# Division and store of the last attention unit moved into the output projection, exact path moved ahead of self-attention, tile-wise score waits, reciprocals on 128x16 tiles

**Profile.** The page is one execution under the profiler, slowest core; times in us unless marked ns, Lnnn a source line. Parts: engine busy times, 40 slices in busy tenths (PEclk is TensorE's granted clock), DMA queues, the critical chain, the costliest instruction groups (busy, mean ns, idle before and its releaser), DMA issues. The chain is left out here.

```text
span 1970.2 us, 34474 instructions
## 1 busy us (share of the span) xinstructions
PE 1772.9 (90%) x13008; PEld 1069.4 (54%) x13008; DVE 1369.1 (69%) x1371; ACT 1091.5 (55%) x1368; POOL 144.2 (7%) x106
## 2 busy tenths in 40 slices
PE   6999699999999999999966888799999999999586
PEld 5888666666666666666624776233333333333463
DVE  5444256666666666666655553599999999999575
ACT  4444255555555555555533222688888888888132
POOL 0000111111111111111101110000000000000000
PEclk9999899999999999999987998799999999999787
DMA  6666201111111111111226422502202202200411
GB/s 231 201 192 197 95 11 60 44 60 43 59 43 59 43 59 43 59 43 59 86 65 207 162 86 107 187 7 97 93 7 97 93 7 97 93 12 7 156 47 60
DMA packets 90191, 166.25 MB, mean 84 GB/s; under 512 B 9744, under 2 KB 43024, under 8 KB 86992
## 3 DMA queue, kind: packets, MB, share of 16 engines
q1 hardware_dynamic: 90064, 164.55, 24.8%
HBM read 109.87 MB, written 54.66 MB: 84 GB/s over the span
## 5 line engine op out<-in xcount | busy, mean ns | idle before, releaser
L1437 ACT ACTIVATE d_p<-d_sc 128x1024 f32<-128x1024 f32 x512 | 497.1, 1023 | 96.7 <-PE d_sc L1351 92.4
L1462 DVE TENSOR_TENSOR d_acc<-d_acc,d_p 128x2048 f32<-128x2048 f32 x192 | 440.0, 2292 | 16.5 <-ACT d_p L1437 7.8
L456 ACT ACTIVATE probs<-sc_ps 128x1024 f32<-128x1024 f32 x256 | 248.6, 1022 | 108.7 <-PE sc_ps L358 89.0
L1364 PE MATMUL d_ops<-d_p,d_v 128*32 128x512 f32 x2048 | 274.3, 608 | 11.9 <-DVE d_o L1467 11.8
L369 PE MATMUL o_ps<-probs,qkv 128*64 128x512 f32 x1024 | 247.7, 605 | 0.0
L551 DVE TENSOR_TENSOR pacc<-pacc,probs 128x1024 f32<-128x1024 f32 x192 | 225.9, 1219 | 13.0 <-ACT probs L456 13.0
L331 PE MATMUL m_ps<-w_hi,xnT_hi 128*128 128x384 f32 x512 | 180.3, 352 | 23.4 <-DVE klo L536 8.9
L439 ACT ACTIVATE sq<-m_ps 128x256 f32<-128x256 f32 x128 | 49.3, 385 | 238.6 <-PE m_ps L333 238.6
L332 PE MATMUL m_ps<-w_lo,xnT_hi 128*128 128x384 f32 x512 | 173.8, 339 | 0.0
L333 PE MATMUL m_ps<-w_hi,xnT_lo 128*128 128x384 f32 x512 | 173.7, 339 | 0.0
L515 DVE TENSOR_REDUCE ss<-sq 128x8 f32<-128x512 f32 x64 | 43.8, 684 | 178.1 <-ACT qkv L440 178.1
(11 more groups left out here) (184 smaller groups left out, 2775.2 us busy)
## 6 DMA issues: line engine op xcount, KB each, us to landing
mask_sb<-mask SPq DMA_DIRECT2D x32, 512.0 KB, 4.6
wo_raw<-ctxT SPq DMA_DIRECT2D x9, 1024.0 KB, 6.4
k_dram<-c_khi SPq DMA_DIRECT2D x32, 256.0 KB, 2.9
k_dram<-c_klo SPq DMA_DIRECT2D x32, 256.0 KB, 3.0
v_dram<-c_wraw SPq DMA_DIRECT2D x32, 256.0 KB, 2.7
r_bc<-rsum_dram SPq DMA_DIRECT2D x32, 256.0 KB, 3.9
attnT_dram<-o_sb SPq DMA_DIRECT2D x16, 512.0 KB, 3.0
boraw<-attnT_dram SPq DMA_DIRECT2D x8, 1024.0 KB, 8.5
```

The lines of the kernel that those rows point to most:

```text
L456: act.activation(probs[j % 2][f][:], sc_ps[f][:], ACT.Exp, scale=DH ** -0.5).then_inc(s_pr, 1)
L1364: last = pe.matmul(o_ps[32 * h:32 * h + 32, :], v_sb[par][:, j, 32 * h:32 * h + 32], probs[s % NP][:, h * HALF:(h + 1) * HALF], start=(j = ...
L1437: act.activation(probs[s % NP][:, pair * 2 * HALF:(pair + 1) * 2 * HALF], sc_ps[group(par, s, pair) % NS][:], ACT.Exp, scale=DK ** -0.5).t ...
L1462: dve.tensor_tensor(acc[f][:], acc[f][:], probs[s % NP][:], ALU.add).then_inc(s_acc, 1)
```

**Timings so far.**

| stretch of the span, us | what runs | length | PE busy | DVE busy | ACT busy | PE clock |
|---|---|---|---|---|---|---|
| 0 to 225 | context, first layernorm | 225.00 | 202.59 | 99.16 | 92.56 | 0.98 |
| 225 to 260 | into self-attention | 35.00 | 23.61 | 11.24 | 11.12 | 0.83, then 0.77 |
| 260 to 988 | self-attention, units 0 to 14 | 728.00 | 716.61 | 492.16 | 384.41 | 1.00 |
| 988 to 1019 | self-attention, last unit | 31.00 | 27.78 | 23.24 | 15.47 | 1.00 |
| 1019 to 1049.4 | between it and the projection's first matmul | 30.40 | 0.00 | 10.93 | 7.13 | 0.51 |
| 1049.4 to 1190 | output projection, first part | 140.60 | 124.94 | 79.50 | 31.40 | 0.92 |
| 1300 to 1800 | cross-attention | 500.00 | 470.83 | 473.42 | 428.99 | 1.00 |

**Task.**

```python
B, N, D, L = 2, 1024, 512, 2048          # batch, tokens, width, context tokens
def self_attention(x):                   # 16 heads of 64
    q, k, v = heads(x @ Wq.T), heads(x @ Wk.T), heads(x @ Wv.T)
    q, k = l2norm(q) * q_scale, l2norm(k) * k_scale
    a = softmax(q @ k.T * 64 ** -0.5)
    return merge(a @ v) @ Wo.T + bo
def cross_attention(y, ctx):             # 16 heads of 32
    a = where(mask == 0, -1e9, heads(y @ w_q.T) / 32 ** 0.5 @ heads(ctx @ w_k.T).T)
    return merge(softmax(a) @ heads(ctx @ w_v.T)) @ w_o.T
def feed_forward(z):                     # 64 units, 16 hidden values each
    s = z @ Win + bin_
    g = (relu(s[..., None] * W1 + b1) * W2).sum(-1) + b2
    return g @ Wout + bout
x = x + self_attention(layernorm(x))
x = x + cross_attention(layernorm(x), ctx)
x = x + feed_forward(layernorm(x))
```

**Modification.** It does four things. The two blocks of the exact path run ahead of the normal self-attention and write to an array of their own; the projection picks one of the two arrays by the flag. During the last self-attention unit the projection's weights are split and its first chunk of attention outputs (batch 0) is loaded and half split; the last unit (batch 1) is divided and stored within the projection, and the clearing of semaphores and the barrier come behind the projection. In both attentions the sums are copied out of PSUM, rearranged through DRAM into a 128x16 tile, inverted there, written back and read spread out; the division follows later in the next unit or half, and only cross-attention's last half still inverts a 128x512 tile. In cross-attention each pair of heads waits for its own score slot and releases its own exponential. The split of the cross output weights moves from the projection to the end of cross-attention, and the mask tiles of a unit are requested ahead of the sums.

```diff
-        attnT_dram = scratch("attnT_dram", (B, PAIRS, P, N))
+        attnT_dram = scratch("attnT_dram", (2, B, PAIRS, P, N))
+        sum1_dram = scratch("sum1_dram", (B, PAIRS, 2, N))
         rsum1_dram = scratch("rsum1_dram", (B, PAIRS, 2, N))
...
+        exact_inputs(nc, sem, xnT_hi, xnT_lo, wqkv, qk_scale, gq_dram, gk_dram, gv_dram, ident, flag)
+        exact_attention(
+            nc, sem, "exact_s_", flag, PAIRS, 2, DH, DH, TT, DH ** -0.5,
+            lambda b, g, h, f, t: [(t[:], gq_dram[b, g, h * DH:(h + 1) * DH, f * HALF:(f + 1) * HALF])],
+            lambda b, g, h, j, t: [(t[:], gk_dram[b, g, h * DH:(h + 1) * DH, bass.ds(j * P, P)])],
+            lambda b, g, h, j: gv_dram[b, g, bass.ds(j * P, P), h * DH:(h + 1) * DH],
+            None,
+            lambda b, g, h, f: attnT_dram[1, b, g, h * DH:(h + 1) * DH, f * HALF:(f + 1) * HALF],
+            None, ones)
+
...
             @block.sync
             def _(sp):
+                def few(dram, p, b):
+
+                    return dram[b, p].rearrange("h t -> (h t)").rearrange("(q v) -> q v", q=P)
+
                 def spread(u, p, b):
 
                     sp.wait_ge(s_dsb, u + 1)
                     for h in range(2):
                         for f in range(NH):
                             r = 32 * (2 * f + h)
-                            sp.dma_start(rsum1_dram[b, p, h:h + 1, f * HALF:(f + 1) * HALF],
-                                         rden_sb[r:r + 1, :]).then_inc(s_dst, 16)
+                            sp.dma_start(sum1_dram[b, p, h:h + 1, f * HALF:(f + 1) * HALF],
+                                         den_sb[r:r + 1, :]).then_inc(s_dst, 16)
                     sp.wait_ge(s_dst, 64 * (u + 1))
+                    sp.dma_start(few_sums[:], few(sum1_dram, p, b)).then_inc(s_few, 16)
+                    sp.wait_ge(s_inv, u + 1)
+                    sp.dma_start(few(rsum1_dram, p, b), few_inverse[:]).then_inc(s_ist, 16)
+                    sp.wait_ge(s_ist, 16 * u + 16)
                     if not (isinstance(u, int) and u == 0):
                         sp.wait_ge(s_quot, u)
                     for h in range(2):
 
                 def store(u, p, b):
                     sp.wait_ge(s_quot, u + 1)
-                    sp.dma_start(attnT_dram[b, p], o_sb[:]).then_inc(s_ost, 16)
...
                 def body(p, first, last):
                     u = 2 * p
+                    load_mask(u + 1, 0)
                     spread(u, p, 0)
-                    load_mask(u + 1, 0)
                     store(u, p, 0)
                     load_mask(u + 1, 1)
                     if not last:
                         sp.wait_ge(s_whi, p + 2)
                         sp.wait_ge(s_wlo, p + 2)
                         load_next(p)
-                    spread(u + 1, p, 1)
                     if not last:
                         load_mask(u + 2, 0)
-                    store(u + 1, p, 1)
-                    if not last:
+                    if last:
+                        load_first()
+                    else:
+                        spread(u + 1, p, 1)
+                        store(u + 1, p, 1)
                         load_mask(u + 2, 1)
+
+                def load_first():
+
+                    source = sp.value_load(flag, min_val=0, max_val=1)
+                    sp.wait_ge(s_wolo, WO_PARTS)
+                    sp.wait_ge(s_ost, 16 * (2 * PAIRS - 1))
+                    for k in range(2):
+                        sp.dma_start(first_part(wo_raw, k), output_tokens(attnT_dram, source, 0, k)).then_inc(s_first[k], 16)
 
                 def load_next(p):
...
-                sp.wait_ge(s_ost, 16 * 2 * PAIRS)
-                sp.wait_ge(s_dst, 64 * 2 * PAIRS)
+                for k in range(2):
+                    sp.wait_ge(s_first[k], 16)
+                sp.wait_ge(s_dst, 64 * (2 * PAIRS - 1))
                 sp.wait_ge(s_wraw, 32 * (PAIRS + 1))
                 sp.wait_ge(s_wo, 16)
...
                                     act.wait_ge(s_proj, 8 * (u + 2))
                                     act.wait_ge(s_lo, 4 * (u + 2))
                                     split_weights_high(act, p + 1)
+                            elif j < 1 + WO_PARTS:
+                                act.wait_ge(s_wo, 16)
+                                act.activation(wo_part(wo_parts[0], j - 1), wo_part(wo_raw, j - 1), ACT.Copy).then_inc(s_wohi, 1)
                         if nxt:
                             exps(u + 1, 1 - b, 0)
+                        else:
+                            act.wait_ge(s_first[0], 16)
+                            act.activation(first_part(o_parts[0], 0), first_part(wo_raw, 0), ACT.Copy).then_inc(s_ohi, 1)
                         collect(u, b, f0)
                         if not last:
                             keep(u + 2, b, 0)
...
-                def invert_sums(u, first=False):
+                def collect_sums(u, first=False, last=False):
                     dve.wait_ge(s_den, u + 1)
                     if not first:
                         dve.wait_ge(s_dst, 64 * u)
-                    dve.reciprocal(rden_sb[:], m_ps[0][:]).then_inc(s_dsb, 1)
+                    if last:
+                        dve.wait_ge(s_wraw, 32 * (PAIRS + 1))
+                    dve.tensor_copy(last_den if last else den_sb[:], m_ps[0][:]).then_inc(s_dsb, 1)
+
+                def invert(u):
+                    dve.wait_ge(s_few, 16 * u + 16)
+                    dve.reciprocal(few_inverse[:], few_sums[:]).then_inc(s_inv, 1)
 
                 def quotient(u):
                     dve.wait_ge(s_osb, u + 1)
                     dve.wait_ge(s_rb, 32 * (u + 1))
-                    dve.tensor_tensor(o_sb[:], o_sb[:], r_bc[:], ALU.mult).then_inc(s_quot, 1)
+                    dve.tensor_tensor(o_sb, o_sb, r_bc, ALU.mult).then_inc(s_quot, 1)
...
                         for j in range(1, TT):
-                            if j == 4 and not f0:
+                            if j == 3 and not f0:
+                                invert(u - 1)
+                            if j == 5 and not f0:
                                 quotient(u - 1)
                             if j in (2, 7):
...
+                            elif 2 <= j < 2 + WO_PARTS:
+                                dve.wait_ge(s_wohi, j - 1)
+                                dve.tensor_tensor(wo_part(wo_parts[1], j - 2), wo_part(wo_raw, j - 2),
+                                                  words(wo_part(wo_parts[0], j - 2)), ALU.subtract).then_inc(s_wolo, 1)
                         if not last:
                             squares(u + 2, 0)
-                        invert_sums(u, f0)
+                        if not nxt:
+                            dve.wait_ge(s_ohi, 1)
+                            dve.tensor_tensor(first_part(o_parts[1], 0), first_part(wo_raw, 0), words(first_part(o_parts[0], 0)),
+                                              ALU.subtract)
+                        collect_sums(u, f0, not nxt)
...
+        def project_outputs(o, w, tail):
+            with ExitStack() as weights:
+                wq = parts(weights, "xwq", DC)
+                output_projection(nc, sem, "b", attnT_dram, flag[0], wo_raw, o, w, tail, bo, x, x1_dram, ident,
+                                  query=(wo_xwqT[EC * P:], wq, q2_dram, ones_block, norm2_q))
+
...
+        project_outputs(o_parts, wo_parts, (last_den, last_few, scaled, sum1_dram, rsum1_dram))
...
+            def spread(it, f):
+
+                c = NH * it + f
+                sp.wait_ge(s_dsb, c + 3)
+                for h in range(4):
+                    sp.dma_start(sum2_dram[it, f, h:h + 1, :], den_sb[f][32 * h:32 * h + 1, :]).then_inc(s_dst, 16)
+                sp.wait_ge(s_dst, 64 * c + 64)
+                sp.dma_start(few_sums[f][:], few(sum2_dram, it, f)).then_inc(s_few, 16)
+                sp.wait_ge(s_inv, c + 1)
+                sp.dma_start(few(rsum2_dram, it, f), few_inverse[f][:]).then_inc(s_ist, 16)
+                sp.wait_ge(s_ist, 16 * c + 16)
+                for h in range(4):
+                    sp.dma_start(r_bc[f][32 * h:32 * h + 32, :], rsum2_dram[it, f, h:h + 1, :].to_broadcast([32, HALF]))\
+                        .then_inc(s_rb, 16)
+
             def store(it, f):
...
-                if r >= NS:
-                    pe.wait_ge(s_pr, exps_done(i, r - NS))
-                elif not first:
-
-                    pe.wait_ge(s_pr, exps_done(i - 1, max(q for q in range(PAIR_STEPS) if q % NS == r % NS)))
+                def slot_free(pair):
+                    r = group(par, s, pair)
+                    if r >= NS:
+                        pe.wait_ge(s_pr, exps_done(i, r - NS))
+                    elif not first:
+
+                        pe.wait_ge(s_pr, exps_done(i - 1, max(q for q in range(PAIR_STEPS) if q % NS == r % NS)))
+
                 for c, (k, q) in enumerate(((k_hi, q_hi), (k_hi, q_lo), (k_lo, q_hi))):
                     for h in range(4):
```

(173 more changed lines are left out.)

74 lines of the change are left out of this document (33 added, 41 removed).

**Estimate beforehand.** It took a serial chain before the output projection, TensorE in self-attention, and VectorE (473) and TensorE (471 of 500 us) in cross-attention as limits; -27 - 2 + 6 - 8 - 16 = -47 gave 1919 us, range 1898 to 1942.

**Effect.** Faster: a run takes 3.3% less time than it did.

The changed kernel takes 1898.74 us (median of four runs, 1891.63 to 1910.11) against 1964.27 us before (1959.71 to 1968.94): a ratio of 0.9668, 95% interval 0.9639 to 0.9698. The profiled execution has a span of 1900.8 us, 69.4 us shorter than the one before.

| stretch | before, us | after, us | difference | predicted |
|---|---|---|---|---|
| start to first projection matmul of self-attention | 213.1 | 218.4 | +5.3 | +6 (with the barrier) |
| self-attention, first to last projection | 756.9 | 751.5 | -5.4 | -8 |
| last projection to the last sums | 47.3 | 44.7 | -2.6 | some delay |
| last sums to the output projection's first matmul | 32.1 | 5.1 | -27.0 | -27 |
| output projection, up to the first cross score | 192.6 | 185.7 | -6.9 | -2 (clock) |

The account below looks back on a forecast made before the run.

Parts of the forecast that it names:

- The gap before the output projection: Between last self-attention unit and output projection: preparing weights and first chunk early removes about 27 of 31.05 us idle TensorE.
- The added splits: In the last self-attention unit: some delay, within about 4 us allowed also for a copy and the block's end.
- The empty exact path: Two empty exact blocks ahead of self-attention cost, with the later barrier, about 6 us, estimated out of 9.8.
- The clock: At the output projection's start: TensorE's clock, 0.51 in the gap, no longer has to recover, saving 2 us.
- Self-attention's reciprocals: In self-attention, where TensorE is the limit, its waits for the 128x512 reciprocal, 8.0 us, go.
- Cross-attention: 37 us of VectorE go over 15 halves, TensorE allows about 30; 17 us counted, less 1 for weight split.
- The way to slower that was named: Late small transfers stall VectorE some 5 us in each of 16 halves and each unit: about 1975 us; slower 0.03.

**Why the prediction had the direction right and cross-attention too small.**

The kernel became 65.5 us faster by the medians, 1964.27 to 1898.74, where 47 us were forecast; 1898.74 lies just above the lower end of the stated range, 1898 us. The main causes are two. Between the last self-attention unit and the output projection 27.0 us of a serial chain went. And in cross-attention 33.4 us went, 28.3 of them because two limits that lay close together were removed at once: VectorE's 128x512 reciprocals and the joined wait for score slots. A gain of 6.9 us in the output projection wasn't forecast.

**The gap before the output projection (forecast -27): right.** From TensorE's last sums to the projection's first matmul it was 32.1 us and is 5.1. The forecast reasoned that the first chunk, of batch 0, doesn't need the last unit, of batch 1, and that is what the trace shows: the projection starts at 1019.70 us, while the last unit's sums only begin to move to DRAM at 1020.09. No run put the old order back; the two traces show the old chain and its absence. The added splits were expected to delay the last unit; it became 2.6 us shorter. VectorE had waited there for a mask tile that was requested behind the sums, and TensorE then waited 1.40 and 1.01 us behind VectorE. VectorE's timeline before and then after, with the idle time and its cause in brackets:

```profile
1000.14 1.22 DVE L566 TENSOR_REDUCE mask_min<-mask_sb 128x1 f32<-128x1024 uint32 x1 [6.05 <-DMA mask_sb<-mask]
```

```profile
992.78 1.21 DVE L635 TENSOR_REDUCE mask_min<-mask_sb 128x1 f32<-128x1024 uint32 x1
```

**The empty exact path (forecast +6 with the later barrier): about right, some 7.** With its two blocks ahead of self-attention, TensorE's wait in front of that stage's first matmul grew by 6.1 us; 0.8 us had been won at the start of the kernel, so that the matmul came 5.3 us later. Before and after:

```profile
PE m_ps L331 <- PEq L985: 6.5, 1, 6.5
```

```profile
PE m_ps L388 <- PEq L823: 12.6, 1, 12.6
```

TensorE's idle time before the first cross score grew from 11.51 to 12.45 us, by the barrier or by the loads behind it.

**The clock (forecast -2): wrong.** It was argued that TensorE's clock would no longer have to recover at the start of the projection. It fell all the same, after 4.02 us without work. The first row is the stretch from the first projection matmul until the matmuls become short, before; the second the same after (length, busy time and instructions of each engine, TensorE's granted clock as a share of 2.4 GHz, transfers):

```profile
1049.40:1054.00 4.60, 4.59 (x11) 3.67 (x12) 2.29 (x1) 0.59 (x1) 1.55 (x1) 0.50 1.04 370
```

```profile
1019.70:1025.40 5.70, 5.70 (x14) 4.44 (x15) 2.29 (x1) 1.80 (x1) 0.00 (x0) 0.50 0.46 153
```

The granted clock is 0.50, 1.2 of 2.4 GHz, in both, and for 1.1 us longer after than before. The projection got 6.9 us shorter for a reason that wasn't forecast, which is told in the last section.

**Self-attention's reciprocals (forecast -8): the mechanism right, the size 5.4.** TensorE's 8.0 us of waits for the 128x512 reciprocal went; with that reciprocal alone put back the waits were 8.0 us again and the stretch 8.3 us longer. Some 2 us came back as short waits of the transposes for the normalised queries and keys: 6.6 us in 13 waits, 4.5 us in one wait before. With the reciprocal put back they stayed, at 6.7 us.

**Cross-attention (forecast -17): the step that failed.** That VectorE was relieved and that TensorE's work was the next bound was right; the size was not. Of the about 30 us that TensorE's idle time allowed (over the whole stage it was 34.5), the forecast counted a little over half, as TensorE's own waits "shrink but don't vanish". They all but vanished: over the whole stage TensorE's idle time fell to 4.6 us. Two stretches that hold 462 exponentials each, before and after:

```profile
1280.00:1800.00 520.00, 490.20 (x5992) 196.70 (x5988) 491.35 (x231) 446.86 (x462) 0.00 (x0) 1.00 0.15 57
```

```profile
1245.00:1735.00 490.00, 486.76 (x5996) 206.76 (x5996) 454.85 (x246) 446.56 (x462) 0.00 (x0) 1.00 0.19 69
```

The columns are length, then TensorE matmuls, weight loads, VectorE, ScalarE and GpSimd, clock, transfers. Before, TensorE was idle for 29.8 of 520 us and VectorE busy for 491; after, TensorE is idle for 3.2 of 490 us. TensorE now waits for almost nothing there, and its own work sets the length of the stage.

What each part is worth was measured with the rest of the change in place, as the time from the first to the last score matmul in one profiled execution each, with TensorE's idle time in it:

| | joined score waits | tile-wise score waits |
|---|---|---|
| reciprocal on 128x512 | 572.3 us, idle 29.8 | 575.1 us, idle 26.8 |
| reciprocal on 128x16 | 563.1 us, idle 22.1 | 544.0 us, idle 4.6 |

The tile-wise waits alone gain nothing, the small reciprocals alone gain 9.2 us, both together 28.3. The times of the whole kernel rank them alike: on one chip 1932.54 us with neither, 1932.35 with the waits alone and 1921.9 with the reciprocals alone, and by the ratio to the kernel before an estimated 1894.5 with both. The reason stands in TensorE's waits. With joined waits the scores of a key tile start only once the first exponential of the tile before has freed its slot, and no exponential starts before all twelve score matmuls are done: 16.9 us of waiting in 490 with the small reciprocals and 17.1 with the wide ones. With 128x512 reciprocals VectorE comes late to the copy of the finished outputs, and TensorE waits there: 20.0 us in 490, even though its waits for exponentials have fallen to 2.8. Behind waits of about 2 us its clock fell to 0.50 seven times there, and the same matmuls kept it busy for 548.3 us in place of 542.5. The forecast had priced the two parts as one sum against one bound; it should have asked what would limit each half of 16 key tiles once both were gone, and found only TensorE's own work. A reciprocal takes 3358 ns on a tile whose copy takes 691. The Trainium skill, "VectorE: DVE Perf Modes", section "First, the fixed hardware budget", says that the reciprocal is an iterative divide with a repeat count of 8; that fits a cost well above a copy's, for which the rows give 4.9 times.

**The way to slower that was named** was that chains of small transfers would come late and stall VectorE. In the stretch above VectorE waits for ScalarE, for TensorE's sums and outputs, and never for a transfer; the chain has five key tiles of time at each of its two steps. The price put on it doesn't add up: some 5 us in each of 16 halves and 16 units are 160 us, while the 1975 us named for it stand 56 above the forecast.

Open stays what made cross-attention 5.1 us shorter, 577.4 to 572.3, with neither of its two parts in place. TensorE's wait for VectorE's copy of the outputs was shorter there, 5.4 us in 490 against 11.8 in 520 before; the later loads and the later division weren't tried by themselves.

**What to carry to other kernels.**

Where three engines of a stage are each busy for over 85% of it, as here, removing one wait alone may show little, because the next limit can stand just below (here 0 and 9 us alone, 28 together); price the parts together, against the work of the engine that remains, and test them apart before one is dropped as useless. A reciprocal over sums that are replicated along partitions is worth the detour through DRAM onto all partitions, if the division can be put off until the transfers have landed. Work at a stage's start that doesn't depend on the last unit of the stage before belongs into that unit.

**What the runs showed of the hardware.**

Two things weren't expected. TensorE's clock stood at 0.50 of full speed, the lower of its two levels, after only 4.02 us without work, as it did after 31.05 us, and within cross-attention even after a wait of 1.67 us, though not after each wait of that length. And 4.3 of the 6.9 us that the projection gained are a wait that came from VectorE and GpSimd shutting each other out. Timeline of VectorE and then of GpSimd before:

```profile
1108.31 8.83 DVE L1619 TENSOR_TENSOR bolo<-boraw,bohi 128x2048 fp32r<-128x2048 f32 x2
1117.07 1.28 DVE L1663 TENSOR_TENSOR bqlo<-bz_ps,bqhi 128x512 fp32r<-128x512 f32 x2
```

```profile
1110.36 4.64 POOL L1609 TENSOR_TENSOR bres<-bres,bbias 128x2048 f32<-128x2048 f32 x1 [3.94 <-DMA bres<-x]
```

And after:

```profile
1079.33 4.48 DVE L1764 TENSOR_TENSOR xnT_lo<-wo_raw,xnT_hi 128x2048 fp32r<-128x2048 f32 x2
```

```profile
1081.80 6.47 POOL L1754 TENSOR_TENSOR bres<-bres,bbias 128x2048 f32<-128x2048 f32 x1 [4.36 <-DMA bres<-x]
```

Before, GpSimd's addition started 2.05 us after VectorE's pair of subtractions, ahead of the second one, which then stood still for it: 8.83 us in place of 4.48. After, it started 2.47 us after, behind the start of the second one, and stood still itself: 6.47 us in place of 4.64. The Trainium skill, "SBUF — State Buffer", section "SBUF: two separate sides", says that VectorE's operations with two SBUF inputs and GpSimd's operations that read SBUF share a pair of ports that the first one holds for its whole instruction while the other is blocked; the traces agree, as 2.05 and 2.47 us lie on either side of the start of the second subtraction. TensorE waited 5.56 us for VectorE there before and 1.23 us after, and 1.23 us in each of the four variants of the changed kernel that were run. Behind the longer wait its clock had also fallen: its next matmul took 0.79 us before and 0.50 after. The stretches behind the wait, before and then after:

```profile
1117.80:1122.80 5.00, 5.00 (x13) 3.94 (x14) 0.54 (x1) 0.00 (x0) 0.00 (x0) 0.56 0.58 212
```

```profile
1084.40:1087.00 2.60, 2.53 (x11) 2.09 (x12) 0.61 (x2) 0.00 (x0) 2.60 (x1) 1.00 0.77 292
```

At 0.56 of full speed these 5 us cost some 2 us more, an estimate from the two clocks; wait and clock together come near the 6.9 us, and smaller differences of both signs weren't followed.

The chunk after it bears this out. There GpSimd's addition came early in the changed kernel too, 2.05 us after the pair of subtractions began; the pair took 8.83 us, and TensorE waited 5.64 us. VectorE and GpSimd in the changed kernel:

```profile
1116.60 8.83 DVE L1764 TENSOR_TENSOR xnT_lo<-wo_raw,xnT_hi 128x2048 fp32r<-128x2048 f32 x2
```

```profile
1118.65 4.63 POOL L1754 TENSOR_TENSOR bres<-bres,bbias 128x2048 f32<-128x2048 f32 x1 [4.01 <-DMA bres<-x]
```

The same with only cross-attention's wide reciprocals put back, which leaves the projection's code as it is:

```profile
1116.18 4.49 DVE L1764 TENSOR_TENSOR xnT_lo<-wo_raw,xnT_hi 128x2048 fp32r<-128x2048 f32 x2
```

```profile
1118.38 6.76 POOL L1754 TENSOR_TENSOR bres<-bres,bbias 128x2048 f32<-128x2048 f32 x1 [4.16 <-DMA bres<-x]
```

Here the addition came 2.20 us after the pair began, VectorE wasn't held up, TensorE waited 1.30 us, and the stretch up to the first cross score took 181.1 us in place of 185.7. So a few tenths of a microsecond in GpSimd's start decide over some 4 to 7 us; which way they fall is a chance of timing and no merit of the change. No run moved GpSimd's start by itself.
